# Graph attention over 32 graphs: x turned in blocks by VectorE instead of by TensorE, and the pieces of a turn dealt anew

**Profiler page.** One profiled execution on the slowest core, in us unless ns is written; L12 is line 12 of the kernel. 1 busy time (PEld: TensorE's weight loads), 2 busy tenths in 40 slices (PEclk: granted clock), 3 DMA queues, 4 the chain that ended last, 5 costly groups with the idle time before them and its releaser, 6 DMA issues.

```text
span 712.2 us, 13302 instructions
## 1 busy us (share of the span) xinstructions
PE 696.6 (98%) x4533; PEld 616.5 (87%) x4533; DVE 391.0 (55%) x1318; ACT 440.9 (62%) x1221; POOL 289.8 (41%) x522
## 2 busy tenths in 40 slices
PE   8899999999999999999999999999999999999995
PEld 7788898988989899898988989899898998989884
DVE  3353556464564746546464564656546464565556
ACT  3475657575665756666575665756566665676672
POOL 2134252533434435253433534435253443535362
PEclk9999999999999999999999999999999999999998
DMA  6998568667587666858667588667768668568602
GB/s 186 254 242 171 156 135 231 139 155 202 112 218 167 177 150 147 213 129 227 136 155 207 106 220 170 173 152 145 212 135 229 129 155 212 107 174 175 156 23 89
DMA packets 66405, 118.78 MB, mean 167 GB/s; under 512 B 15513, under 2 KB 41762, under 8 KB 66338
## 3 DMA queue, kind: packets, MB, share of 16 engines
q1 hardware_dynamic: 65600, 116.55, 68.2%
q10 hardware_dynamic: 738, 1.38, 0.7%
HBM read 29.82 MB, written 12.58 MB: 60 GB/s over the span
## 4 chain that ended last, share of the span: by engine, by line
PE 92%; DMA 2%; DVE 2%; SPq 1%; POOL 1%; ACT 1%; ACTq 1%; issue 0%; POOLq 0%; DVEq 0%
PE proj_bank L676 35%; PE ctx_bank L676 17%; PE score_bank L694 13%; PE turned_bank L707 11%; PE proj_bank L721 8%; PE ctx_bank L721 4%; PE proj_bank L734 2%; DMA y_sb<-in_x_dram 2%; PE ctx_bank L734 1%; DMA qk_stack<-qk_flat 1%; PE turned_bank L803 1%; POOL probs L378 1%; DVE stats L615 1%; PE score_bank L828 0%; SPq L314 0%
## 5 line engine op out<-in xcount | busy, mean ns | idle before, releaser
L378 POOL TENSOR_SCALAR probs<-probs,inv_col 128x256 f32<-128x256 f32 x384 | 182.6, 494 | 339.4 <-DVE inv_col L565 339.4
L441 ACT ACTIVATE probs<-probs,low_col 128x256 f32<-128x256 f32 x384 | 191.7, 501 | 136.2 <-DVE low_col L557 136.2
L557 DVE CUSTOM_DVE_ANT_0 probs<-score_bank,mask 128x256 f32<-128x256 f32 x384 | 139.4, 418 | 45.1 <-PE score_bank L694 45.1
L694 PE MATMUL score_bank<-qk_stack 128*128 128x256 f32 x768 | 111.0, 288 | 3.4 <-DMA qk_stack<-qk_flat 3.4
L694 PEld LDWEIGHTS score_bank<-qk_stack 128*128 128x128 f32 x768 | 102.4, 191 | 11.3 <-issue 6.2
L707 PE MATMUL turned_bank<-ident,probs 128*128 128x128 f32 x768 | 100.3, 273 | 2.5 <-POOL probs L378 2.5
L450 ACT COPY probs_t<-turned_bank 128x512 f32<-128x512 f32 x192 | 101.3, 579 | 1.2 <-PE turned_bank L707 1.2
L707 PEld LDWEIGHTS turned_bank<-ident,probs 128*128 128x128 f32 x768 | 89.2, 141 | 10.4 <-POOL probs L378 3.6
L595 DVE SCALAR_TENSOR_TENSOR qk_flat<-proj_bank,bias_cols,qk_flat 128x512 fp32r<-128x512 f32 x63 | 47.3, 751 | 70.2 <-ACT qk_flat L473 70.2
L441 ACT ACTIVATION_READ_ACCUMULATOR probs<-probs,low_col 128x1 f32 x384 | 72.2, 188 | 0.0
L391 POOL TENSOR_TENSOR y_sb<-y_sb,bf_row 128x384 f32<-128x384 f32 x64 | 64.0, 1021 | 6.8 <-DMA y_sb<-in_x_dram 6.8
(11 more groups left out here) (111 smaller groups left out, 1219.3 us busy)
## 6 DMA issues: line engine op xcount, KB each, us to landing
qk_stack<-qk_flat SPq DMA_DIRECT2D x95, 384.0 KB, 4.2
qk_stack<-qk_flat SPq DMA_DIRECT2D x285, 128.0 KB, 3.9
y_sb<-in_x_dram SPq DMA_DIRECT2D x16, 768.0 KB, 5.8
x_raw<-in_x_dram SPq DMA_DIRECT2D x15, 768.0 KB, 7.5
out_dram<-y_sb SPq DMA_DIRECT2D x15, 768.0 KB, 5.1
adj_raw<-in_adj_dram SPq DMA_DIRECT2D x16, 128.0 KB, 7.5
x_raw<-in_x_dram SPq DMA_DIRECT2D x2, 384.0 KB, 5.4
out_dram<-y_sb SPq DMA_DIRECT2D x4, 192.0 KB, 1.9
```

What stands on the lines that cost most here:

```text
L378: nc.gpsimd.tensor_scalar(tile, tile, inv_col[:, at:at + 1], 1.0, ALU.mult, ALU.mult).then_inc(scaled, 1)
L441: nc.scalar.activation(tile, tile, ACT.Exp, bias=low_col[:, at:at + 1], scale=-1.0, accum_out=sum_col[:, at:at + 1]).then_inc(exp_done, 1)
L557: nc.vector.tensor_tensor_reduce(out=probs[:, u % 2, k], in0=score_bank[(2 * u + h) % 3][:, q * S:(q + 1) * S], in1=mask[:, i.par, (u % 2) ...
L694: mm = nc.tensor.matmul(banks[h][:, q * S:(q + 1) * S], qk_stack[:, c, h, 0, rows], qk_stack[:, c, h, part, keys], start=part == 1, stop=p ...
```

**Timings so far.**

| | before |
|---|---|
| time, median of 3 runs (lowest to highest) | 715.12 us (714.0 to 716.3) |
| time of the profiled execution | 713.97 us |
| its span | 712.2 us |
| TensorE matmuls busy | 696.6 us (98%) |
| TensorE weight loads busy | 616.5 us (87%) |
| VectorE busy | 391.0 us (55%) |
| ScalarE busy | 440.9 us (62%) |
| GpSimd busy | 289.8 us (41%) |
| chain that ended last: share of TensorE | 92% |
| mean granted clock of TensorE | 0.992 of full speed |
| DMA packets, of them under 512 B | 66405, 15513 |

**Computes.**

```python
def reference(x, adj, Wq, bq, Wk, bk, Wv, bv, Wf, bf):   # x (32, 256, 384) f32, adj (32, 256, 256) bool
    # reshaped by head: 6 heads of 64
    q, k, v = heads(x @ Wq + bq), heads(x @ Wk + bk), heads(x @ Wv + bv)
    scores = einsum('bhqd,bhkd->bhqk', q, k) / sqrt(64)
    probs = softmax(scores + where(adj, 0.0, -9e15)[:, None], axis=-1)
    ctx = einsum('bhqk,bhkd->bhqd', probs, v)             # heads joined again: (32, 256, 384)
    return layernorm(x + ctx @ Wf + bf)                   # over the last axis, eps 1e-5
```

**Patch.**

- x of a later pair is no longer transposed by TensorE. It is loaded by four DMAs, one for each quarter of 96 features, into 32 partitions each, in runs of 384 bytes; VectorE then turns each 32x32 block in SBUF (`turn_x`, in the fourth unit), ScalarE copies the high half and VectorE subtracts it (`split_x`, at the end of the sixth unit; in the first turn of the fifth, for pair 2, and of the first, for pair 1). The features come out in another order, feature 3p + c in partition p of chunk c, so the weights of q, k and v are loaded in that order, and the transposes of the first x take every third feature.
- `x_raw` holds one pair instead of two. The last pair's residual is loaded into it and normalised there.
- Three of the four output pieces o of a pair move from the second and the fourth unit into the sixth, and v fills the third and fourth. Moments and normalisation of a pair come in the second and third unit a turn later than before, and so does its store. GpSimd adds the bias to the residual at the end of a turn and in the first unit of the next, and builds the masks in the third and fourth unit instead of the first and second.
- The pieces of the first, second and last two turns are dealt anew; two more pieces of v are made before the first turn. The x of pair 1 is loaded ahead of the first stacks.

```diff
--- before.py
+++ after.py
@@ -70,7 +70,13 @@
     x_rows = x.rearrange("b s d -> (b s) d").rearrange("(j t p) d -> j p t d", t=T, p=P)
     out_rows = out.rearrange("b s d -> (b s) d").rearrange("(j t p) d -> j p t d", t=T, p=P)
     adj_rows = adj.rearrange("b s k -> (b s) k").rearrange("(j t p) k -> j p t k", t=T, p=P)
-    weights = [w.rearrange("(c p) n -> p c n", p=P) for w in (wq, wk, wv, wf)]
+    BLOCK = 32
+    QUADS = P // BLOCK
+    quads = [slice(a * BLOCK, (a + 1) * BLOCK) for a in range(QUADS)]
+    x_blocks = x.rearrange("b s d -> (b s) d").rearrange("(j b t) (a d) -> j a t b d", b=N // BLOCK, t=BLOCK, a=QUADS)
+    weights = [w.rearrange("(p c) n -> p c n", p=P) for w in (wq, wk, wv)] + [wf.rearrange("(c p) n -> p c n", p=P)]
     WQ, WK, WV, WF = range(4)
@@ -81,49 +87,49 @@
     WORK = [
         ([], [("q", 1, 0)], [("c", -1, 0), ("c", -1, 1), ("c", -1, 2)]),
-        ([("k", 1, 0)], [("o", -1, 0)], [("o", -1, 1)]),
+        ([("k", 1, 0)], [("o", -1, 0)], []),
         ([("q", 1, 1)], [("k", 1, 1)], [("v", 1, 0)]),
-        ([("o", -1, 2)], [("o", -1, 3)], [("v", 1, 1)]),
+        ([("v", 1, 1), ("v", 1, 2)], [("v", 1, 3)], []),
         ([("q", 1, 2)], [("k", 1, 2)], []),
-        ([("v", 1, 2), ("v", 1, 3)], [("x", 2, 0), ("x", 2, 1)], [("x", 2, 2)]),
+        ([("o", -1, 1), ("o", -1, 2)], [("o", -1, 3)], []),
     ]
     WORK_FIRST = [
         ([("q", 0, 2)], [("k", 0, 2)], []),
-        ([("v", 0, 2), ("v", 0, 3), ("x", 1, 0)], [("x", 1, 1)], [("x", 1, 2)]),
-        ([("q", 1, 0)], [("k", 1, 0)], []),
+        ([], [("q", 1, 0)], [("k", 1, 0)]),
         ([("q", 1, 1)], [("k", 1, 1)], []),
-        ([("q", 1, 2)], [("k", 1, 2)], []),
-        ([("v", 1, 0), ("v", 1, 1)], [("v", 1, 2)], [("v", 1, 3)]),
+        ([("q", 1, 2)], [("k", 1, 2)], [("v", 1, 0)]),
+        ([("v", 1, 1)], [("v", 1, 2)], [("v", 1, 3)]),
+        ([], [], [("q", 2, 0)]),
     ]
     WORK_SECOND = [
-        ([("x", 1, 0), ("x", 1, 1)], [("x", 1, 2)], [("c", -1, 0), ("c", -1, 1), ("c", -1, 2)]),
-        ([("q", 1, 0)], [("k", 1, 0)], [("o", -1, 0)]),
-        ([("q", 1, 1)], [("k", 1, 1)], [("o", -1, 1)]),
-        ([("o", -1, 2)], [("o", -1, 3)], [("v", 1, 0)]),
-        ([("q", 1, 2)], [("k", 1, 2)], [("v", 1, 1)]),
-        ([("v", 1, 2), ("v", 1, 3)], [("x", 2, 0), ("x", 2, 1)], [("x", 2, 2)]),
+        ([("c", -1, 0), ("c", -1, 1)], [("k", 1, 0)], [("c", -1, 2)]),
+        ([], [("o", -1, 0)], []),
+        ([("q", 1, 1)], [("k", 1, 1)], [("v", 1, 0)]),
+        ([("v", 1, 1), ("v", 1, 2)], [("v", 1, 3)], []),
+        ([("q", 1, 2)], [("k", 1, 2)], []),
+        ([("o", -1, 1), ("o", -1, 2)], [("o", -1, 3)], []),
     ]
     WORK_BEFORE_LAST = [
         ([], [("q", 1, 0)], [("c", -1, 0), ("c", -1, 1), ("c", -1, 2)]),
-        ([("k", 1, 0)], [("o", -1, 0)], [("o", -1, 1)]),
+        ([("k", 1, 0)], [("o", -1, 0)], []),
         ([("q", 1, 1)], [("k", 1, 1)], []),
-        ([("o", -1, 2)], [("o", -1, 3)], []),
+        ([("v", 1, 0)], [("v", 1, 1)], []),
         ([("q", 1, 2)], [("k", 1, 2)], []),
-        ([("v", 1, 0)], [("v", 1, 1)], []),
+        ([("o", -1, 1), ("o", -1, 2)], [("o", -1, 3)], []),
     ]
     WORK_LAST = [
-        ([], [("v", 0, 2)], [("c", -1, 0), ("c", -1, 1), ("c", -1, 2)]),
-        ([("v", 0, 3)], [("o", -1, 0)], []),
-        ([("o", -1, 1)], [], []),
-        ([("o", -1, 2)], [], []),
+        ([], [("v", 0, 2)], [("v", 0, 3)]),
+        ([], [("c", -1, 0), ("c", -1, 1), ("c", -1, 2)], []),
+        ([], [("o", -1, 0)], []),
+        ([("o", -1, 1)], [("o", -1, 2)], []),
         ([("o", -1, 3)], [], [("c", 0, 0)]),
-        ([], [], [("c", 0, 1)]),
+        ([("c", 0, 1)], [], []),
     ]
     WORKS = {0: WORK_FIRST, 1: WORK_SECOND, PAIRS - 2: WORK_BEFORE_LAST, PAIRS - 1: WORK_LAST}
     FIRST = [("x", 0, 5), ("x", 1, 6), ("x", 2, 7), ("q", 0, 0), ("k", 0, 1), ("q", 1, 2), ("k", 1, 3), ("v", 0, 4),
-             ("v", 1, 0)]
+             ("v", 1, 0), ("v", 2, 1), ("v", 3, 7)]
     FIRST_X = FIRST[:C]
@@ -171,7 +177,11 @@
         bf_row = sb("bf_row", [P, D], F32)
         w_high = sb("w_high", [P, 4, C, D], F32R)
         w_low = sb("w_low", [P, 4, C, D], F32R)
-        x_raw = sb("x_raw", [P, 2, T, D], F32)
+        x_raw = sb("x_raw", [P, N // BLOCK, C * BLOCK], F32)
+        xt = sb("xt", [P, C * N], F32)
+        first_rows = xt[:].rearrange("p (t d) -> p t d", t=T)
         xt_high = sb("xt_high", [P, C, N], F32R)
         xt_low = sb("xt_low", [P, C, N], F32R)
...
@@ -285,8 +302,9 @@
         def _(sp):
             def load_x(j):
-                wait(sp, x_turned, j.plus(-2).count(C, C))
-                sp.dma_start(x_raw[:, j.par], x_rows[j.n]).then_inc(x_loaded[j.par], 16)
+                wait(sp, x_all_turned, j.plus(-2).count(1, 1))
+                for a in range(QUADS):
+                    sp.dma_start(x_raw[quads[a]], x_blocks[j.n, a]).then_inc(x_loaded, 16)
             def load_adj(j):
@@ -295,6 +313,11 @@
             def load_resid(j):
+                if j.n == PAIRS - 1:
+                    sp.wait_ge(x_all_turned, PAIRS - 1)
+                    sp.dma_start(last_y_tile, x_rows[j.n]).then_inc(last_resid_loaded, 16)
+                    return
                 wait(sp, out_stored[j.par], j.plus(-2).dma())
                 if j.n < 2:
@@ -317,43 +340,51 @@
             def store(j):
                 wait(sp, normed, j.count(T, T))
-                sp.dma_start(out_rows[j.n], y_sb[:, j.par]).then_inc(out_stored[j.par], 16)
+                sp.dma_start(out_rows[j.n], y_of(j)).then_inc(out_stored[j.par], 16)
             def turn(i):
                 if i.n == 0:
                     stack_heads(i, 2)
                 if i.n + 2 < PAIRS:
                     load_x(i.plus(2))
+                elif i.n == PAIRS - 2:
+                    load_resid(i.plus(1))
                 if 0 < i.n < PAIRS - 1:
                     load_adj(i.plus(1))
-                load_resid(i)
                 if i.n + 1 < PAIRS:
-                    for c in range(C):
-                        stack_heads(i.plus(1), c)
-                if i.n >= 1:
-                    store(i.plus(-1))
+                    stack_heads(i.plus(1), 0)
+                if i.n >= 2:
+                    store(i.plus(-2))
+                if i.n + 1 < PAIRS:
+                    stack_heads(i.plus(1), 1)
+                if 0 < i.n < PAIRS - 1:
+                    load_resid(i)
+                if i.n + 1 < PAIRS:
+                    stack_heads(i.plus(1), 2)
             for n in range(2):
                 half = slice(n * QT, (n + 1) * QT)
-                sp.dma_start(x_raw[:, 0, half], x_rows[0][:, half]).then_inc(first_x_loaded[n], 16)
+                sp.dma_start(first_rows[:, half], x_rows[0][:, half]).then_inc(first_x_loaded[n], 16)
             sp.dma_start(w_raw[WK], weights[WK]).then_inc(w_loaded[WK], 16)
             sp.dma_start(w_raw[WV], weights[WV]).then_inc(w_loaded[WV], 16)
             load_adj(Pair(0))
             sp.dma_start(bf_row[:], bf.partition_broadcast(P)).then_inc(bias_loaded, 16)
             load_adj(Pair(1))
+            load_x(Pair(1))
             stack_heads(Pair(0), 0, (0,))
-            load_x(Pair(1))
             stack_heads(Pair(0), 1)
+            load_resid(Pair(0))
             sp.wait_ge(w_ready[WK], 1)
             sp.dma_start(w_raw[WF], weights[WF]).then_inc(w_loaded[WF], 16)
             turns(turn)
             last = Pair(PAIRS - 1)
+            store(last.plus(-1))
             for t in range(T):
                 sp.wait_ge(normed, last.count(T, t + 1))
-                sp.dma_start(out_rows[PAIRS - 1][:, t], y_sb[:, last.par, t]).then_inc(last_stored, 16)
+                sp.dma_start(out_rows[PAIRS - 1][:, t], last_y_tile[:, t]).then_inc(last_stored, 16)
             for par in range(2):
                 sp.wait_ge(out_stored[par], 16 * (PAIRS // 2 - par))
             sp.wait_ge(last_stored, 16 * T)
...
@@ -402,12 +436,19 @@
             def turn(i):
                 for u in range(UNITS):
                     scale_probs(i, u)
-                    if u < 2 and i.n + 1 < PAIRS:
-                        build_mask(i.plus(1), u)
-                    if u in (2, 3):
+                    if u in (2, 3) and i.n + 1 < PAIRS:
+                        build_mask(i.plus(1), u - 2)
+                    if u == 0 and i.n:
+                        for t in range(1, T):
+                            add_bias(i.plus(-1), t)
+                    if u == 1 and i.n >= 2:
+                        make_rstd(i.plus(-2))
+                    if u == 5 and i.n + 1 < PAIRS:
+                        add_bias(i, 0)
+                    if i.n + 1 == PAIRS and u in (2, 3):
                         add_bias(i, 2 * u - 4)
                         add_bias(i, 2 * u - 3)
-                    if u == 4 and 0 < i.n < PAIRS - 1:
+                    if i.n + 1 == PAIRS and u == 4:
                         make_rstd(i.plus(-1))
```

(87 more changed lines are left out.)

**Outcome.** Change in run time: -1.6%.

The changed kernel takes 702.62 us (median; 702.32 to 703.68) against 714.56 us for the kernel before on the same chip (711.08 to 716.3): a ratio of 0.984, 95% interval 0.980 to 0.988. It is faster by 12 us where 18.5 us were forecast. The profiled execution took 703.68 us; its span of 701.9 us is 10.3 us shorter than that of the kernel before.

The account below looks back on a forecast made before the run. The prediction took TensorE to bound the kernel, busy 696.6 of 712.2 us. From 715.1 us it took 18.5 for the x transposes and 2 for waits, added 2 for VectorE's slack: 696.6 us, range 690 to 706.

Parts of the forecast that it names:

- 18.5 us were forecast: TensorE's twelve transposes of x, 1.23 us in each of 15 turns, leave it: 18.5 us less.
- 2 us had been allowed: Added cost over the turns for VectorE's little slack at the end of the sixth unit: 2 us.
- A microsecond of TensorE's work is worth a microsecond, so long as the other engines keep their deadlines: TensorE, busy 696.6 of 712.2 us, sets the time; work taken out of a turn shortens it equally.
- VectorE's three output pieces, two ahead of the reciprocal, eat the slack: Sixth unit: output pieces join the split of x on VectorE, two before the reciprocal; 2 us allowed over the turns.
- 2 us won in the first turns: TensorE's few waits, 3.4 us for stacked q and k and 2.5 us for scaled probabilities, shrink: 2 us won.
- VectorE has room: VectorE, busy 391 us, takes three block transposes a turn at 0.75 us each: 2.3 us a turn, 34 in all.
- x as small packets could land too late: Four times as many x packets on queues 68% busy; x might land after VectorE wants it in the fourth unit.
- The rival: Small packets cost the present average, x lands late, VectorE stalls before the masks: about 722 us; chance of slower 0.07.

**Why the prediction was right in direction and 6 us too low.**

**The main cause.** The kernel became 12 us faster because twelve transposes of x left TensorE in each of 15 turns. (A turn works one pair of graphs, in six units.) TensorE is busy 97 to 98% of the span, and an ordinary turn fell from 42.81 to 41.95 us. With twelve idle transposes put back in the same unit the turn was 42.79 us and the kernel took 715.5 us in its one run, the time of the kernel before.

**Where the rest of the forecast gain went.** The two profiled spans differ by 10.3 us, 8.2 us less than the forecast 18.5. The first two turns fell about 5.5 us short; the later ones lost 4.8 us where 2 us had been allowed.

**"A microsecond of TensorE's work is worth a microsecond, so long as the other engines keep their deadlines."** The condition failed, and with it the size. The x piece took 1.23 us a turn, but a turn became only 0.86 us shorter. In the first unit of the next turn TensorE now stood for the bank that holds q, until VectorE had taken q's low half: the unit grew from 9.44 to 9.83 us. The forecast allowed 2 us for such waits over all turns. Over the third to the fourteenth turn it was 12 x (1.23 - 0.86) = 4.4 us, and the fifteenth lost another 0.36 us. With that wait removed the turn came out 1.34 us shorter than before, so the price of a microsecond was right.

**"VectorE's three output pieces, two ahead of the reciprocal, eat the slack."** The right engine and the right unit, but another link of the chain. The reciprocal was in time. What came late was the subtraction that makes x's low halves (x, q and k are kept as a high half and the rest, the low half), behind the last output piece: it held up the next masks, those the exponentials and q's low half, and that the bank. The step left out that VectorE and GpSimd slow each other. The subtractions now read both inputs from SBUF, and the change had put GpSimd's addition of the bias beside them; there they took 2.37 us. With the twelve transposes put back they stood in the same place, but the addition was done before they started: they took 1.88 us, the masks came 0.49 us earlier after the scores, and the wait, 0.47 us of the first unit, was gone.

With the subtractions moved ahead of the last output piece alone, the wait for the bank went as well, yet the kernel still took 702.1 us: they now ran beside GpSimd's scaling and stretched it from 1.84 to 3.15 us, and TensorE waited for that. With the subtractions moved to where GpSimd has nothing to scale or add, TensorE had no such wait: the turn took 41.47 us and the kernel 696.8 us. So the gain given back in the later turns was the price of three subtractions late in VectorE's order and beside GpSimd's work. That 696.8 us is also the number of the forecast is luck: that kernel still has the loss of the first two turns, and no use for the 2 us allowed.

**"2 us won in the first turns."** This step failed by more than any other. The wait for the first stack, the q and k that DMAs put together for the scores, did fall, from 3.4 to 1.0 us; the waits for scaled probabilities did not (2.5 and 2.4 us). But the third turn began only 0.2 us earlier, where three x pieces (3.7 us) and the forecast 2 us should have made 5.7. In the new deal the projections of pair 1 come earlier, and ScalarE must wait twice, 4.0 and 6.9 us, for stacks that land at about 45 and 57 us, where it had waited once before, 5.7 us. TensorE stood for 2.0 us for probabilities behind the first of these waits and for 3.7 us for the bank behind the second, and after the longer wait its granted clock was 0.50 for 6 us. With v of pair 1 ahead of those projections the kernel took 699.2 us, 3.5 us less. With all of the first two turns dealt as before, without x, it took 703.5 us, but that order had a new wait of 3.5 us of its own. The rest of the loss is not settled: the transfers kept all 16 DMA engines busy until about 58 us in both kernels.

**"VectorE has room."** It had. A block transpose of 128x512 elements took 0.87 us on average (the estimate was 0.75), the 45 of them 36.6 us of VectorE's time (34 forecast), and VectorE was busy for 61% of the span. Busy share was not the point: one piece of that time stood in the wrong place.

**"x as small packets could land too late."** It did not: the quarters landed 4.9 us after their issue. The rival had priced each added packet like the average one, and gave no sum for its 722 us; the queue's engines were busy 40 us more in all, against 23,504 packets x 118 ns / 16 = 173 us by that price (118 ns from 68.2% of 16 x 712.2 us over 65,600 packets).

**Was the new deal needed?** As the subtractions stood, yes, which the forecast did not price. With x off TensorE but the output pieces where they were before, a turn took 43.1 us and the kernel 717.1 us. The x pieces had also been work that TensorE did while the probabilities of the sixth unit were scaled and x was split; without them TensorE stood about 0.4 us for the first and 1.1 us for what hangs on the second. Whether the old places would do with the subtractions moved is not shown.

**What to carry to other kernels.**

When work leaves a full engine, look at what the removed time had been covering: here it hid a chain over VectorE and GpSimd, and part of the gain came back as a wait there. Busy shares do not tell whether an engine has room; follow the first instruction that starts late, back to the one that stands ahead of it in that engine's order. When an operand moves from PSUM to SBUF, see which GpSimd work runs at the same time: here 0.5 us of such an overlap in each turn was worth 0.5 us of the turn.

**What the runs showed of the hardware.**

The subtraction of 128x512 elements took 676 ns on average with one input in PSUM, in the kernel before, and 823 ns with both inputs in SBUF, in the changed kernel (up to 1,185 ns), the lengthening falling where GpSimd worked at the same time; in the kernel that subtracts while GpSimd rests it took 678 to 691 ns also from SBUF. The collision goes both ways: GpSimd's scaling of 128x256 elements, 479 ns as a rule, took up to 1,353 ns in the kernel that subtracts right behind the reciprocal, beside the scaling.

TensorE's clock fell to its level of 1.2 GHz after a wait of 3.7 us in the changed kernel (0.50 granted for 6 us; a piece of v took 3.05 instead of 1.56 us), and also after one of 2.0 us (0.50 from 48.3 to 50.3 us).
